# A tile layer whose two normalisations, affine step and signs share one stage, and whose sort has tie terms and row bases added by TensorE

## The chip, the cores and the metric

The kernel runs on one core of a Trainium2 chip (trn2). The metric is the device time of one execution in microseconds (us), lower is better. A core has five engines that run their own instruction streams: TensorE (PE, with its weight loads shown as PEld), VectorE (DVE), ScalarE (ACT), GpSimd (POOL) and SyncE (SP, which issues most DMAs). They wait for one another by semaphores. The profiler writes one record for each instruction of one execution.

## The reference, cut to what matters

The model is an audio tower of four layers on 16 sequences of 371 tokens with 128 channels. Each layer adds an attention block and a feed-forward block to the residual `h`. The change is in the feed-forward block of the third layer (called the tile layer here), and in two normalisations of the second layer, where some of its work is done ahead.

```python
h = h + _L2_ffn_ref(_layernorm(h, axis=-1), gamma, beta, Wd, ...)

def _layernorm(x, axis=-1, eps=1e-05):
    return (x - mean(x)) / sqrt(var(x) + eps)

def _L2_ffn_ref(x, gamma, beta, Wd, spline_bases, spline_slopes, Wu, scale):
    mu = x.mean(-1, keepdims=True)
    var = ((x - mu) ** 2).mean(-1, keepdims=True)
    xn = (x - mu) * rsqrt(var + EPS) * gamma + beta      # a second normalisation, of a normalised x
    xf = xn.reshape(N, D)
    tile_sigs = sign(Wd.mean(axis=1))                    # 64 tiles x 128 channels
    cluster_sigs = sign(tile_sigs.reshape(8, 8, D).mean(1))
    in_sigs = sign(xf)
    best_c = argmax(in_sigs @ cluster_sigs.T, axis=-1)   # first of equal scores wins
    tile_scores = (in_sigs @ tile_sigs.T).reshape(N, 8, 8)
    sc = tile_scores[best_c]
    tidx = best_c * 8 + argmax(sc, axis=-1)              # one of 64 tiles for each token
    ...                                                  # the tile's two matrices and spline
    return x + y.reshape(B, S, D)
```

## The kernel before

Activations lie channel by token: 128 partitions (channels) by 6144 tokens (16 sequences padded to 384), in fp32, in `h` and `xn`. The program is a list of stages. Each stage opens a block in which every engine has its own program, and a stage starts when all engines have left the one before, so the stages follow one another in time and what a stage costs is the time from its first to its last instruction.

A normalisation stage (`norm_stage`, L135) goes over the tokens in six chunks of W = 1024 columns. For each chunk TensorE subtracts the mean (L161, a matmul with a centring matrix into one of three PSUM pairs `cen`), ScalarE squares (L189), TensorE averages the squares over the channels (L170, into the one PSUM pair `var`), ScalarE takes the logarithm of the variance plus eps (L199) and the exponential of minus half of it (L202), and VectorE multiplies the centred chunk by the result (L213). TensorE may overwrite a `cen` pair three chunks later, when VectorE has read it, and `var` when the logarithm has read it. `ln3b` (with a scale, a shift and a residual, L215 and L218) and `ln4` are such stages of the second layer.

The tile layer (`tiles_layer`, L2726) runs `ln6` (h to xn), `ln6b` (xn to `xf`), then `route_stage` and `sort_stage`, then `scatter_stage`, which writes the tokens in sorted order to memory. Before it `load_stage` issues the layer's constants from SP.

`route_stage` (L2242) does the affine step on all 6144 columns (L2277), takes the signs of the tokens in two instructions (L2280, L2282), loads the 64 tile matrices in four quarters of 16 through two buffers (L2261), sums each (L2286), and makes the signs of the 64 tiles and 8 clusters (`sigs`, 72 columns). POOL fills small constants.

`sort_stage` (L2308): for each of the 48 groups of 128 tokens TensorE multiplies the signs with `sigs` (L2347, 72 columns, seven groups to a PSUM bank); ScalarE copies the seven banks to `sc` (L2368). VectorE then picks the tile: it makes keys that prefer the lower number at a tie (score times 8 or 64 minus the number, L2387 and L2392), takes the maximum, adds 65536 to the tiles of the best cluster (L2398), takes the maximum again (L2399) and writes a one where the key equals it (L2400). `one` is bf16 and lies by tile, 48 groups side by side, so in the order of `key` (group, tile) its elements are 96 bytes apart. A running sum along it (L2403) and twelve matmuls of 512 columns (L2357, L2358) rank the tokens in their tiles in six PSUM banks, while VectorE works out the number of 128-row blocks of each tile and each tile's first row `offset` (L2407 to L2416), adds it bank by bank (L2427), multiplies by `one` (L2430), and sums over the tiles (L2431): that is the row of each token.

## Time and profile before

| what | us |
|---|---|
| three runs: lowest, median, highest | 4899.17, 4902.63, 4907.45 |
| the profiled execution: own time, span | 4898.67, 4896.9 |
| `load_stage` of the tile layer, SP's first and last issue | 3281.96, 3290.60 |
| `ln6`: first matmul, end of the last multiplication | 3291.48, 3321.05 |
| `ln6b`: first matmul, end of the last multiplication | 3321.39, 3349.66 |
| `route_stage`: first and last instruction of VectorE | 3350.00, 3380.48 |
| `sort_stage`: first matmul, last instruction of VectorE | 3381.03, 3446.71 |
| `scatter_stage`: first transpose | 3447.25 |

The times after the first two lines count from the start of the span. The part that the change touches lasts from 3291 to 3447, 3% of the span. Busy shares of the whole span (PE 82%, VectorE 56%, ScalarE 46%) say nothing on it: each stage has its own bound, and an engine that is idle in one stage can do no work of the next.

### The profile page before, as it was taken

The page shows a single profiled execution, that of the slowest core. Times are in us where ns is not written, and L with a number is a line of the kernel's source. Part 1 is how long each engine was busy: PE and PEld are TensorE (multiplying, and loading weights), DVE is VectorE, ACT ScalarE, POOL GpSimd, SP SyncE. Part 2 cuts the span into 40 slices and gives each one's busy share as a digit, 9 for nine tenths or more (in the row PEclk, how much of TensorE's full clock was granted, in tenths as well). Part 3 has the DMA queues.
Part 4 walks back from the last instruction along what each step waited for, and adds up shares of the span by engine and source line. Part 5 has one row for each costly group of instructions (what it writes and reads, how often), then busy time and mean ns, then how long its engine had stood idle before and what let it go on. Part 6 is the DMA issues. An engine that isn't in the chain of part 4 may idle for free. (4 is left out here: it accounts for less than half of the span.)

```text
span 4896.9 us, 79258 instructions
## 1 busy us (share of the span) xinstructions
PE 4000.5 (82%) x23175; PEld 2477.9 (51%) x23175; DVE 2754.1 (56%) x8262; ACT 2243.4 (46%) x5399; POOL 1146.0 (23%) x1644
## 2 busy tenths in 40 slices
PE   7999995788885999889999999983277777488595
PEld 4555552333333555446666666651266666256353
DVE  0566665344433222446666666646399999265464
ACT  2565553233443333244454454533277777144242
POOL 0333330100002600612222222210411111400635
PEclk8999997687876999889999999996699999698797
DMA  3300000222210211210000000001111111100233
GB/s 111 130 0 0 0 0 0 50 52 50 56 26 16 82 35 35 68 49 1 1 1 1 1 1 1 1 11 34 42 49 49 48 48 45 44 1 1 82 87 91
DMA packets 258520, 171.58 MB, mean 35 GB/s; under 512 B 126529, under 2 KB 237555, under 8 KB 257139
## 3 DMA queue, kind: packets, MB, share of 16 engines
q1 hardware_dynamic: 221410, 113.04, 8.2%
q0 software_dynamic: 20736, 48.07, 3.3%
q10 hardware_dynamic: 16128, 7.35, 0.5%
q8 instruction: 137, 2.24, 0.2%
q14 instruction: 109, 0.89, 0.1%
HBM read 110.89 MB, written 73.71 MB: 38 GB/s over the span
## 5 line engine op out<-in xcount | busy, mean ns | idle before, releaser
L2625 ACT ACTIVATE spl_line<-spl_hn,spl_dicept,spl_dslope 128x128 f32<-128x128 f32 x1008 | 399.9, 480 | 89.3 <-ACT spl_y L2613 58.0
L2584 PE MATMUL psum<-spl_table,spl_part 128*128 128x128 f32 x3584 | 420.4, 276 | 0.0
L2584 PEld LDWEIGHTS psum<-spl_table,spl_part 128*128 128x128 f32 x3584 | 411.1, 193 | 0.2 <-issue 0.2
L2680 DVE SCALAR_TENSOR_TENSOR spl_part<-spl_hn,spl_line 128x128 f32<-128x128 f32 x1792 | 371.1, 283 | 0.1
L1803 PE MATMUL psum<-at_both 128*128 128x128 f32 (+2 forms) x1536 | 329.7, 358 | 0.2 <-DVE at_bent L1924 0.2
L1096 DVE TENSOR_REDUCE at_qk<-psum 128x2 f32<-128x742 f32 x192 | 178.5, 931 | 266.4 <-PE psum L958 265.3
L438 POOL TENSOR_SCALAR at_probs<-at_probs,at_inverse 128x371 f32<-128x371 f32 x384 | 218.9, 589 | 394.4 <-DVE at_inverse L594 394.4
L1947 POOL TENSOR_SCALAR at_probs<-at_probs,at_inverse 128x128 f32<-128x128 f32 (+2 forms) x384 | 193.9, 517 | 468.0 <-DVE at_inverse L1911 460.3
L1803 PEld LDWEIGHTS psum<-at_both 128*128 128x128 f32 x1536 | 246.0, 190 | 111.0 <-issue 56.1
L555 ACT ACTIVATE at_probs<-at_probs,at_negmax 128x371 f32<-128x371 f32 x384 | 228.8, 597 | 157.5 <-DVE at_negmax L583 157.5
L1840 ACT ACTIVATE at_both<-psum 128x256 f32<-128x256 f32 (+2 forms) x192 | 114.6, 597 | 403.1 <-DVE at_both L1889 403.1
L1465 PE MATMUL psum<-moe,ex_xT 128*128 x480 | 270.0, 645 | 0.6 <-DVE ex_lin L1554 0.3
L1567 DVE TENSOR_TENSOR ex_hid<-psum,ex_silu 128x512 f32<-128x512 f32 x120 | 83.0, 692 | 309.9 <-PE psum L1471 309.9
L605 DVE COPY at_probsT<-psum 128x768 f32<-128x768 f32 x192 | 183.9, 958 | 129.6 <-PE psum L498 128.5
L583 DVE CUSTOM_DVE_ANT_0 at_probs<-psum,w_shut 128x371 f32<-128x371 f32 x384 | 191.7, 537 | 95.7 <-PE psum L481 95.6
L1036 ACT ACTIVATE at_probsT<-psum 128x742 f32<-128x742 f32 (+1 forms) x192 | 151.1, 789 | 177.5 <-PE psum L978 177.3
L2542 POOL DMA_INDIRECT spl_table<-in_tile_rows,table_row x112 | 107.1, 956 | 532.1 <-ACT spl_y L2613 524.7
L1433 PEld LDWEIGHTS psum<-moe,ex_hT 128*128 128x128 f32 x1440 | 179.1, 191 | 95.8 <-issue 94.2
L1385 POOL DMA_INDIRECT part_x<-moe_xtok,moe_row x192 | 188.0, 979 | 146.8 <-POOLq L2864 88.9
L1433 PE MATMUL psum<-moe,ex_hT 128*128 x1440 | 213.9, 285 | 4.1 <-ACT ex_hT L1494 1.1
L1916 DVE COPY at_probsT<-psum 128x768 f32<-128x768 f32 (+2 forms) x192 | 131.4, 684 | 146.4 <-PE psum L1819 146.3
L2670 DVE TENSOR_SCALAR spl_line<-spl_hn,spl_dslope,spl_dicept 128x128 f32<-128x128 f32 x784 | 210.8, 356 | 4.2 <-ACT spl_hn L2606 3.8
(404 smaller groups left out, 8792.7 us busy)
## 6 DMA issues: line engine op xcount, KB each, us to landing
ex_xs<-part_x SPq DMA_DIRECT2D x240, 64.0 KB, 1.9
part_y<-ex_y SPq DMA_DIRECT2D x240, 64.0 KB
flat_qkv<-at_tok SPq DMA_DIRECT2D x48, 256.0 KB, 2.0
at_flat<-flat_qkv SPq DMA_DIRECT2D x96, 100.0 KB, 2.4
part_x<-in_zeros SPq DMA_DIRECT2D x17, 512.0 KB, 11.5
sorted_x<-in_zeros SPq DMA_DIRECT2D x14, 512.0 KB, 26.1
spl_xs<-sorted_x SPq DMA_DIRECT2D x112, 64.0 KB, 1.7
sorted_y<-spl_y ACTq DMA_DIRECT2D x112, 64.0 KB, 1.5
```

Of the source, the lines that this page charges most:

```text
L438: ins = nc.gpsimd.tensor_scalar(prow, prow, inverse[:, s % RING, e:e + 1], 1.0, ALU.mult, ALU.mult)
L555: nc.scalar.activation(prow, prow, ACT.Exp, scale=-1.0, bias=negmax[:, s % RING, e:e + 1], accum_out=rowsum[:, s % RING, e:e + 1]).then_in ...
L583: nc.vector.tensor_tensor_reduce(probs[:, s % RING, e, 0:T], S[s % 2][:, e, 0:T], chip.shut[:, 2 * P - t * P:2 * P - t * P + T], -1.0, 3e3 ...
L1385: nc.gpsimd.indirect_dma_start(chip.part_x[h], bass.IndirectOffsetOnAxis(ap=moe.row[:, j:j + 1], axis=0), moe.xtok[:, j // 2, :], None).th ...
L1433: mm = nc.tensor.matmul(Y[:, 0:P], hT[:, n % 2, f * P:(f + 1) * P], down, start=(f == 0), stop=(f == F - 1))
L1465: nc.tensor.matmul(A[n % 2][:, :], xT[:, n % 2, :], first).then_inc(gate_done, 1)
L1803: mm = nc.tensor.matmul(SU[:, e, 0:(j + 1) * P], both[:, q % 2, j, e, (u - j) * P:(u - j + 1) * P], both[:, q % 2, j, e, near(j):CH], star ...
L1947: ins = nc.gpsimd.tensor_scalar(prow, prow, inverse[:, r % RING, e:e + 1], 1.0, ALU.mult, ALU.mult)
L2584: mm = nc.tensor.matmul(Y[k % 2][:, 0:P], part[:, k % 2, g, :], table[:, k, P:2 * P], start=(at == 0), stop=(at == GRID - 1))
L2625: nc.scalar.activation(line[:, k % 2, g, :], hn[:, k % 2, :], ACT.Identity, scale=dslope[:, k % 2, g:g + 1], bias=dicept[:, k % 2, g:g + 1 ...
L2670: ins = nc.vector.tensor_scalar(line[:, j, g, :], hn[:, j, :], dslope[:, j, g:g + 1], dicept[:, j, g:g + 1], ALU.mult, ALU.add)
L2680: nc.vector.scalar_tensor_tensor(out=part[:, j, g, :], in0=hn[:, j, :], scalar=g / GRID, in1=line[:, j, g, :], op0=ALU.is_ge, op1=ALU.mult ...
```

## The change

`ln6`, `ln6b` and most of `route_stage` become one stage, `tile_norm_stage`. It uses that a centred, normalised chunk has mean zero and variance v/(v+eps), so the factor of the second normalisation comes from the same variance: a second logarithm and exponential in ScalarE (with scale 1+eps and bias eps squared) give it, and VectorE multiplies the same centred chunk twice, into `xn` and into `xf`. The affine step and the two instructions of the signs follow chunk by chunk, one chunk behind. The sums of the tile matrices are made earlier: `ln3b` loads all 64 in four DMAs without waits, and `ln4` sums a quarter on VectorE ahead of each of its chunks 1 to 4. In `sort_stage` the scores come out of TensorE as keys: `sigs` is scaled by 64 and 8, and a matmul of one row first writes minus the number into each bank. `one` is written in its own order, and it is now `key` that is read with steps of 256 bytes. The number of blocks comes from rounding in three short instructions. The first rows come from six more matmuls of one row into the ranking banks, and VectorE multiplies a bank by `one` straight away, writing `key` in steps of 256 bytes.

```diff
+def tile_norm_stage(nc, chip, src, dst, twice):
...
+            for n in range(N):
+                if n + 1 < N:
+                    square(n + 1)
+                act.wait_ge(averaged, n + 1)
+                if n >= 2:
+                    act.wait_ge(scaled_twice, n - 1)
+                nc.scalar.activation(rstd[:, n % 2, :].rearrange("p (k c) -> p k c", k=2), var, ACT.Ln,
+                                     bias=chip.eps[:, 0:1]).then_inc(logged, 1)
+                nc.scalar.activation(rstd2[:, n % 2, :].rearrange("p (k c) -> p k c", k=2), var, ACT.Ln,
+                                     bias=chip.eps_squared[:, 0:1], scale=1.0 + EPS).then_inc(logged_twice, 1)
+                act.wait_ge(logged, n + 1)
+                nc.scalar.activation(rstd[:, n % 2, :], rstd[:, n % 2, :], ACT.Exp, scale=-0.5).then_inc(rooted, 1)
+                act.wait_ge(logged_twice, n + 1)
+                nc.scalar.activation(rstd2[:, n % 2, :], rstd2[:, n % 2, :], ACT.Exp,
+                                     scale=-0.5).then_inc(rooted_twice, 1)
...
+            def signs(n):
+                cols = slice(n * W, (n + 1) * W)
+                dve.wait_ge(scaled_twice, n + 1)
+                nc.vector.tensor_scalar(twice[:, cols], twice[:, cols], chip.f2_gamma[:, 0:1], chip.f2_beta[:, 0:1],
+                                        ALU.mult, ALU.add).then_inc(affine, 1)
+                if n >= 2:
+                    dve.wait_ge(signed, n - 1)
+                dve.wait_ge(affine, 2 * n + 1)
+                nc.vector.tensor_scalar(pos_sig[:, n % 2, :], twice[:, cols], 0.0, None, ALU.is_gt).then_inc(affine, 1)
+                dve.wait_ge(affine, 2 * n + 2)
+                nc.vector.scalar_tensor_tensor(out=chip.in_sigs[:, cols], in0=twice[:, cols], scalar=0.0,
+                                               in1=pos_sig[:, n % 2, :], op0=ALU.is_lt,
...
+            for n in range(N):
+                cols = slice(n * W, (n + 1) * W)
+                dve.wait_ge(rooted, n + 1)
+                nc.vector.tensor_tensor(halves(dst[:, cols]), cen[n % 3], halves(rstd[:, n % 2, :]),
+                                        ALU.mult).then_inc(scaled, 1)
+                dve.wait_ge(rooted_twice, n + 1)
+                nc.vector.tensor_tensor(halves(twice[:, cols]), cen[n % 3], halves(rstd2[:, n % 2, :]),
+                                        ALU.mult).then_inc(scaled_twice, 1)
+                if n >= 1:
+                    signs(n - 1)
+            signs(N - 1)
...
+            for b in range(NBANK):
+                n0, n1 = b * PER_BANK, min((b + 1) * PER_BANK, NTILE)
+                wide = (n1 - n0) * SIGS
+
+                nc.tensor.matmul(chip.bank[b][:, 0:wide], chip.ones_bf[0:1, :], chip.tile_bias[0:1, 0:wide],
+                                 start=True, stop=False)
+                for n in range(n0, n1):
+                    mm = nc.tensor.matmul(chip.bank[b][:, (n - n0) * SIGS:(n - n0 + 1) * SIGS],
+                                          chip.in_sigs[:, n * P:(n + 1) * P], chip.sigs[:, :], start=False,
+                                          stop=(n == n1 - 1))
+                mm.then_inc(scored, 1)
...
                 nc.tensor.matmul(chip.bank[g][:, :], chip.ones_bf[:, :], upto[:, tiles, :], start=True, stop=False)
-                nc.tensor.matmul(chip.bank[g][:, :], chip.not_before[:, :], one[:, tiles, :], start=False,
+                nc.tensor.matmul(chip.bank[g][:, :], chip.not_before[:, :], one[:, tiles, :], start=False, stop=False)
+            pe.wait_ge(step, 11)
+            for g in range(RBANKS):
+                nc.tensor.matmul(chip.bank[g][:, :], chip.blocks_row[0:1, :],
+                                 first_blk[0:1, :].unsqueeze(1).broadcast_to([1, RB, TILES]), start=False,
                                  stop=True).then_inc(ranked, 1)
...
-            then(nc.vector.scalar_tensor_tensor(out=keyc[:, :, :], in0=sc[:, :, TILES:SIGS], scalar=float(CLUSTERS),
-                                                in1=row(chip.minus_tile[:, 0:CLUSTERS], cl), op0=ALU.mult, op1=ALU.add))
...
-            then(nc.vector.scalar_tensor_tensor(out=key[:, :, :], in0=sc[:, :, 0:TILES], scalar=float(TILES),
-                                                in1=row(chip.minus_tile[:, :], big), op0=ALU.mult, op1=ALU.add))
...
-            then(nc.vector.tensor_tensor(one[:, :, :], key[:, :, :], best[:, :].unsqueeze(2).broadcast_to(big),
-                                         ALU.is_equal))
+            by_tile = [P, TILES, NTILE]
+            then(nc.vector.tensor_tensor(one_t[:, :].rearrange("p (t n) -> p t n", t=TILES),
+                                         key[:, :, :].rearrange("p n t -> p t n"),
+                                         best[:, :].unsqueeze(1).broadcast_to(by_tile), ALU.is_equal))
...
+            then(nc.vector.tensor_scalar(nblk[:, :], chip.bank[RBANKS][:, 0:TILES], 1.0 / P, (P - 1.0) / (2 * P),
+                                         ALU.mult, ALU.add))
+            then(nc.vector.tensor_scalar(nblk[:, :], nblk[:, :], ROUND, None, ALU.add))
+            then(nc.vector.tensor_scalar(nblk[:, :], nblk[:, :], -ROUND, None, ALU.add))
...
-                nc.vector.tensor_tensor(key[:, tiles, :], chip.bank[g][:, :].rearrange("p (n t) -> p n t", t=TILES),
-                                        row(offset[:, :], [P, RB, TILES]), ALU.add).then_inc(placed, 1)
+                nc.vector.tensor_tensor(key[:, tiles, :].rearrange("p n t -> p t n"),
+                                        chip.bank[g][:, :].rearrange("p (n t) -> p t n", t=TILES),
+                                        one[:, tiles, :].rearrange("p n t -> p t n"), ALU.mult).then_inc(placed, 1)
             dve.wait_ge(placed, RBANKS)
-            then(nc.vector.tensor_tensor(key[:, :, :], key[:, :, :], one[:, :, :], ALU.mult))
...
+def load_tile_constants(nc, sp, chip, dram):
+
+    rows = dram["tile_rows"].rearrange("(t p) c -> p t c", p=P)
+    for k in range(4):
+        tiles = slice(k * TILES // 4, (k + 1) * TILES // 4)
+        sp.dma_start(chip.tile_wd[:, tiles, :], rows[:, tiles, 0:P]).then_inc(chip.tile_wd_in, 16)
...
+def make_tile_constants(nc, dve, chip, n):
+
+    if 1 <= n <= 4:
+        tiles = slice((n - 1) * TILES // 4, n * TILES // 4)
+        dve.wait_ge(chip.tile_wd_in, 64)
+        nc.vector.tensor_reduce(chip.tile_sums[:, tiles], chip.tile_wd[:, tiles, :], AX.X,
+                                ALU.add).then_inc(chip.tile_summed, 1)
...
-    chip.minus_tile = later("minus_tile", [P, TILES])
```

The first place is VectorE from the second normalisation of the tile layer to the sums of the tile matrices. `xnT` is `xn`, `xfT` is `xf`, and the buffers of a normalisation stage are named `ln` or `ln6b`. Before:

```order
L213 TENSOR_TENSOR xfT<-psum,ln6b_rstd 128x1024 x6
L137 UNCONDITIONAL_BRANCH
L2271 UNCONDITIONAL_BRANCH
L2274 CAST not_before<-w_not_before 128x128
L2277 TENSOR_SCALAR xfT<-xfT,w_f_gamma,w_f_beta 128x6144
L2280 TENSOR_SCALAR route_pos_sig<-xfT 128x6144
L2282 SCALAR_TENSOR_TENSOR in_sigs<-xfT,route_pos_sig 128x6144
L2286 TENSOR_REDUCE route_wsum<-route_wd 128x16 x4
```

The same place of the change, from the last of the short instructions that make `sigs` to the second chunk's signs:

```order
L2351 TENSOR_SCALAR sigs<-ln_above 128x8
L2373 TENSOR_TENSOR xnT<-psum,ln_rstd 128x1024
L2376 TENSOR_TENSOR xfT<-psum,ln_rstd 128x1024
L2373 TENSOR_TENSOR xnT<-psum,ln_rstd 128x1024
L2376 TENSOR_TENSOR xfT<-psum,ln_rstd 128x1024
L2359 TENSOR_SCALAR xfT<-xfT,w_f_gamma,w_f_beta 128x1024
L2364 TENSOR_SCALAR ln_pos_sig<-xfT 128x1024
L2366 SCALAR_TENSOR_TENSOR in_sigs<-xfT,ln_pos_sig 128x1024
L2373 TENSOR_TENSOR xnT<-psum,ln_rstd 128x1024
L2376 TENSOR_TENSOR xfT<-psum,ln_rstd 128x1024
L2359 TENSOR_SCALAR xfT<-xfT,w_f_gamma,w_f_beta 128x1024
L2364 TENSOR_SCALAR ln_pos_sig<-xfT 128x1024
```

The three instructions over 6144 columns became eighteen over 1024 between the multiplications, and the four sums are gone from here.

The second place is the end of the ranking on TensorE in `sort_stage`. Before:

```order
L2358 MATMUL psum<-sort_one,not_before 128x512
L2357 MATMUL psum<-sort_upto,ones_bf 128x512
L2358 MATMUL psum<-sort_one,not_before 128x512
L2357 MATMUL psum<-sort_upto,ones_bf 128x512
L2358 MATMUL psum<-sort_one,not_before 128x512
L2361 MATMUL psum<-sort_diag,w_average 128x128
```

The same place of the change:

```order
L2437 MATMUL psum<-sort_one,not_before 128x512
L2436 MATMUL psum<-sort_upto,ones_bf 128x512
L2437 MATMUL psum<-sort_one,not_before 128x512
L2440 MATMUL psum<-sort_first_blk,blocks_row 128x512 x6
L2444 MATMUL psum<-sort_diag,w_average 128x128
```

A bank was complete with each second matmul; now all six banks are completed one after another behind the twelfth.

## Rows read from the trace of the kernel before

**Rows 1.** Timeline of `ln6`: start, us, engine, line, tiles, count, idle before.

```profile
3291.48 6.60 PE L161 MATMUL psum<-hT,w_centre 128*128 128x512 f32 x8 [10.39 <-PEq L2883]
...
3302.07 1.22 DVE L213 TENSOR_TENSOR xnT<-psum,ln_rstd 128x1024 f32<-128x1024 f32 x1 [20.39 <-ACT ln_rstd L202]
...
3303.27 1.11 ACT L199 ACTIVATE ln_rstd<-psum,w_eps 128x1024 f32<-128x1024 f32 x1 [0.32 <-PE psum L170]
...
3304.41 1.06 ACT L202 ACTIVATE ln_rstd<-ln_rstd 128x1024 f32<-128x1024 f32 x1
...
3305.38 1.02 ACT L189 ACTIVATE ln_sq<-psum 128x1024 f32<-128x1024 f32 x1
```

**Rows 2.** Timeline of `route_stage`, and the first matmul of `sort_stage`.

```profile
3350.10 2.73 POOL L2266 MEMSET not_first<- 128x3072 bf16 x1
3350.14 5.91 DVE L2277 TENSOR_SCALAR xfT<-xfT,w_f_gamma,w_f_beta 128x6144 f32<-128x6144 f32 x1
...
3356.08 3.52 DVE L2280 TENSOR_SCALAR route_pos_sig<-xfT 128x6144 bf16<-128x6144 f32 x1
3359.63 6.56 DVE L2282 SCALAR_TENSOR_TENSOR in_sigs<-xfT,route_pos_sig 128x6144 bf16<-128x6144 f32 x1
...
3381.03 3.04 PE L2347 MATMUL psum<-sigs,in_sigs 128*128 128x72 bf16 x48 [34.86 <-PEq L2242]
```

**Rows 3.** Timeline of `sort_stage` up to the ranking.

```profile
3381.64 3.43 ACT L2368 ACTIVATE sort_sc<-psum 128x504 f32<-128x504 f32 x7 [31.94 <-PE psum L2347]
3385.10 0.56 DVE L2387 SCALAR_TENSOR_TENSOR sort_keyc<-sort_sc,w_minus_tile 128x384 f32<-128x384 f32 x1 [4.62 <-ACT sort_sc L2368]
...
3386.88 3.36 DVE L2392 SCALAR_TENSOR_TENSOR moe<-sort_sc,w_minus_tile 128x3072 f32<-128x3072 f32 x1
...
3397.05 14.66 DVE L2400 TENSOR_TENSOR sort_one<-moe,sort_best 128x3072 bf16<-128x3072 f32 x1
```

**Rows 4.** Timeline of `sort_stage` from the last ranking matmul on.

```profile
3432.65 1.48 PE L2358 MATMUL psum<-sort_one,not_before 128*128 128x512 bf16 x1
...
3434.17 0.69 DVE L2427 TENSOR_TENSOR moe<-psum,sort_offset 128x512 f32<-128x512 f32 x1 [1.87 <-PE psum L2358]
3434.89 7.82 DVE L2430 TENSOR_TENSOR moe<-moe,sort_one 128x3072 f32<-128x3072 f32 x1
```

**Rows 5.** VectorE's groups by shape: tiles, shapes, count, busy us, mean ns.

```profile
L218 DVE SCALAR_TENSOR_TENSOR hT<-xnT,w_a_beta,hT 128x1024 f32<-128x1024 f32 x6 | 7.7, 1285 | 0.2
...
L701 DVE TENSOR_SCALAR fp_t<-fp_t 128x1536 f32<-128x1536 f32 x4 | 3.8, 960 | 0.1
...
L326 DVE TENSOR_SCALAR w_a_wT<-w_a_wT,sn_root 128x1024 f32<-128x1024 f32 x1 | 0.7, 746 | 0.0
```

**Rows 6.** Engines by stretch: busy us (count) of each, granted clock, DMA share, GB/s.

```profile
3303.00:3320.00 17.00, 13.02 (x29) 4.99 (x28) 5.37 (x6) 13.79 (x14) 0.00 (x0) 1.00 0.00 0
...
3381.00:3385.00 4.00, 3.04 (x48) 2.89 (x48) 0.00 (x0) 3.36 (x7) 0.00 (x0) 0.50 0.02 4
```

**Rows 7.** Timeline of SP while it issues the tile layer's constants.

```profile
3282.82 0.42 SPq L2887 DMA_DIRECT2D w_minus_tile<-in_minus_tile  x1
```

**Rows 8.** Timeline of VectorE in `ln4`.

```profile
1497.36 1.22 DVE L213 TENSOR_TENSOR xnT<-psum,ln_rstd 128x1024 f32<-128x1024 f32 x1 [2.21 <-ACT ln_rstd L202]
1501.18 1.23 DVE L213 TENSOR_TENSOR xnT<-psum,ln_rstd 128x1024 f32<-128x1024 f32 x1 [2.60 <-ACT ln_rstd L202]
```

**Rows 9.** Instructions on the buffers of the tile matrices, and time to landing.

```profile
L2286 DVE TENSOR_REDUCE route_wsum<-route_wd x4: 2275/2282/2287, 3366.1 to 3377.0; 128x16 f32<-128x2048 f32 x4
...
DMA to landing us min/median/max: 5.6/6.0/8.2
```

**Rows 10.** One line on TensorE: bf16 matmuls by width, ns min, median, max.

```profile
L1219 PE MATMUL psum<-rt_upto,rt_ones_bf x6: 267/344/634, 1547.1 to 4535.0; 128*128 128x128 bf16 x2, 128*128 128x192 bf16 x2, 128*128 128x512 bf16 x1, 128*128 128x384 bf16 x1
```

**Rows 11.** VectorE's groups by shape: a strided bf16 write, a strided fp32 read.

```profile
L1264 DVE TENSOR_TENSOR rt_one<-rt_key,rt_keymax 128x384 bf16<-128x384 f32 x4 | 8.3, 2068 | 0.1
...
L1309 DVE TENSOR_REDUCE rt_place<-rt_ranked_key 128x96 f32<-128x768 f32 x2 | 2.9, 1458 | 0.1
```

More of the change, by code:

```diff
@@ L151, in norm_stage, with _ @@
         cen, var = chip.pairs[0:3], chip.pairs[3]
+        if on_sync is not None:
+            @block.sync
+            def _(sp):
+                on_sync(sp)
         minus_mean = chip.centre if centre is None else centre
@@ L208, in _ @@
                 cols = slice(n * W, (n + 1) * W)
+                if between is not None:
+                    between(dve, n)
                 dve.wait_ge(rooted, n + 1)
@@ L2280, in _ @@
-            nc.vector.tensor_scalar(pos_sig[:, :], xg, 0.0, None, ALU.is_gt).then_inc(step, 1)
+            nc.vector.tensor_scalar(chip.sigs[:, t], above[:, t], float(TILES), None, ALU.mult)
             dve.wait_ge(step, 3)
-            nc.vector.scalar_tensor_tensor(out=chip.in_sigs[:, :], in0=xg, scalar=0.0, in1=pos_sig[:, :],
-                                           op0=ALU.is_lt, op1=ALU.subtract).then_inc(step, 1)
-            for k in range(4):
-                dve.wait_ge(loaded[k % 2], 16 * (k // 2 + 1))
-                nc.vector.tensor_reduce(wsum[:, k * QUARTER:(k + 1) * QUARTER], wd[:, k % 2, :, :], AX.X,
-                                        ALU.add).then_inc(summed, 1)
```

180 lines of the change are left out of this document (108 added, 72 removed).

## The prediction

> **What bounds the kernel now.** I first read the timeline of the part that changes, since stages follow one another and each microsecond that a stage loses or gains is one of the program. In `ln6` [rows 1] VectorE starts its first multiplication 10.59 us after the first matmul, and from then on waits for ScalarE: of a chunk, ScalarE does a square (1.02), a logarithm (1.11) and an exponential (1.06) while VectorE does one multiplication (1.22). `ln6b` repeats this. In `route_stage` only VectorE works, and the loads are waited for. From the first matmul of `ln6` (3291.48) to that of `sort_stage` (3381.03) it is 89.55 us [rows 1, 2]. In `sort_stage` the chain is ScalarE's copies, then VectorE's keys and its 14.66 us write of `one` [rows 3], then twelve ranking matmuls, during which VectorE's block counts are hidden, then a multiplication of 7.82 us [rows 4].
>
> **The merged stage.** The first multiplication needs the exponential, which now stands behind a second logarithm: 10.59 + 1.11 + 0.03 = 11.73 us after the first matmul [rows 1]. ScalarE's chunk is 1.02 + 2 x 1.11 + 2 x 1.06 = 5.36, with short gaps 5.45. VectorE's chunk is two multiplications of 1.22, the affine step, a comparison and a combining instruction. By shape [rows 5], the affine step with pointer scalars over 1024 columns is 0.75; the comparison, between 0.96 for 1536 and the slope, 0.69; the combination 6.56 x 1024 / 6144 and its fixed part, 1.23 (1.28 in the nearest row): 5.1, with gaps 5.3. So ScalarE sets the pace by a little, and VectorE hides behind it. TensorE does not: its eight matmuls take 3.5 us of 5.45, and in `ln6`, where it was busy 13.0 of 17 us, the granted clock stayed at 1.00 (2.4 GHz) [rows 6]; that it does so with less to do is an assumption, priced in the bounds. A `cen` pair is free 1.25 us after the second exponential, filled 1.9 later, and ScalarE comes to it 5.4 after that exponential; `var` is filled 2.0 after the second logarithm, and two exponentials and a square (3.2) stand between: neither wait is on the path.
> Four such periods bring the multiplication of chunk 4 to 11.73 + 21.8 = 33.5. From there VectorE works without a pause, since signs lag a chunk: four multiplications (4.9) and three sets of signs (3 x 2.67 = 8.0), 13 gaps of 0.03: 13.3. End at 46.8, the next stage's first matmul 0.55 later: 47.4 instead of 89.55, **-42.2**. VectorE's nine short instructions ahead of the loop (casts and `sigs`, over 504 columns or fewer) hide in the 11.7 us ahead of the first multiplication; without that cover they would cost 2 to 3 us, by an estimate of 0.2 to 0.3 each. POOL's fills hide there too. Bounds for the stage: 45 (ScalarE overlaps the ends of its instructions, as it did by 0.1) to 53 (1 us more for each chunk, if PSUM reads of the engines or a clock of 1.2 GHz hold up `var`).
>
> The affine step took 5.91 us for what the comparison did in 3.52; POOL's fill of 2.73 us began 0.04 us earlier [rows 2], so I take 2.4 of it as waiting. The Trainium skill, "SBUF — State Buffer", section "Who interferes with whom", says that a VectorE instruction in a two-port mode and a GpSimd instruction block one another entirely, whoever comes second. The rows agree: 5.91 - 2.73 is near 3.2. By a sixth of the old row instead, an affine step would be 0.98, and the three in the tail would add 0.7.
>
> **Work moved ahead.** SP issues one constant less, 0.47 us from issue to issue [rows 7], and the stage waits for SP's last: **-0.5**. Two more constants at the program's start lie beside 40 us of convolution: 0. In `ln4` VectorE was idle for 2.21 or 2.60 us ahead of each multiplication [rows 8], where now four sums of 2.28 stand [rows 9]: 0.1 late twice, **+0.2** (0 to 2). Ahead of them is a wait for 4 MB, issued at the start of `ln3b`; one quarter landed in 5.6 to 8.2 us [rows 9], so four in at most 33. The first sum's turn comes about 41 us after the issue, by `ln6`'s length (3291.48 to 3321.05, 29.6 us) and the first multiplication's end 11.8 us into a stage [rows 1]. What queues behind that wait is every multiplication of `ln4`.
>
> **Scores.** Seven matmuls of one row and up to 504 columns come in. Before, 48 matmuls took 3.04 us [rows 2], 0.44 a bank, at a granted clock of 0.50 (1.2 GHz) [rows 6], after 34.86 us without a matmul [rows 2]. TensorE will be idle for some 12 us in the merged stage's tail, so I keep that clock. The like of the new matmul took 0.63 for 512 and 0.27 for 128 columns [rows 10], 0.96 ns a column: 0.45 each, behind one another. A bank then takes 0.9 us, above ScalarE's 0.49 for its copy [rows 3], and TensorE sets the end: 7 x 0.9 + 0.7 for the last copy = 7.0 after the first matmul, not 4.07: **+3.0** (+1.4 with columns at half the price, to +3.3).
>
> **Keys.** Two instructions drop, 0.60 and 3.39 with their gaps [rows 3]: **-4.0**.
>
> **Writing `one`.** 14.66 us for 3072 elements [rows 3] is 4.7 ns each; a plain one over 3072 takes 3.36 (L2392), 1.04 each. The bf16 write in 96-byte steps is what differs, and the small write of the routers agrees (2068 ns for 384, 5.0 each, [rows 11]). Now the write is plain and an fp32 read steps by 256 bytes. Such a read took 1458 ns for 768 (1.7 each) in runs of 8 [rows 11]; the bf16 read in the old multiplication, in runs of 64, 7.82 for 3072 (2.5 each) [rows 4]. Runs are 48 here; I take 2.5: 7.8 us, **-6.8** (3.36 to 14.66: -11.3 to 0).
>
> **After the ranking.** Before, the last ranking matmul starts at 3432.65 and the multiplication ends at 3442.71: 10.06 us [rows 4]. Now the twelfth matmul (1.48) is followed by one-row matmuls; the first bank is ready about 0.5 later, the others every 0.45, faster than VectorE takes them: 1.95. Then six multiplications of 512 elements with PSUM read and `key` written in 256-byte steps. No row shows an fp32 write of this kind. Bounds: 0.69, if steps cost nothing [rows 4]; 0.16 + 512 x 0.0049 = 2.65 as for the bf16 writes. Nearest in element size (4 bytes) and step is the strided fp32 read, in direction the bf16 write; I take the longer of the read prices, 2.5 ns each, 1.44: 1.95 + 6 x 1.47 = 10.8, **+0.7** (-3.8 to +7.9). The block counts shrink on VectorE but were hidden behind twelve matmuls and still are: 0.
>
> [...]
>
> **Sum.** -42.2 - 0.5 + 0.2 + 3.0 - 4.0 - 6.8 + 0.7 = -49.6. The profiled execution took 4898.67, 4.0 under the median of 4902.63 and 0.5 under the lowest run; 4849.1 on its scale (the span of 4896.9 and 1.8 around it), **4853** on the median's.
>
> **Rivals.**
> 1. *The fp32 write in steps costs what the bf16 write costs.* For it: both go to another line each time, and 4.7 and 5.0 ns are two rows of one kind. Against: their elements are half as wide, and the two reads show that prices of one direction differ by half. Six multiplications of 2.65: +7.2 over the forecast, 4860.
> 2. *fp32 steps are free, or nearly.* Against: 1458 ns where a plain 768 would take 0.96. Both parts fall to 3.36 and 0.69: -4.4 and -4.5, 4844.
> 3. *The merged stage does less than it says*: with two engines at 5.3 and 5.4 us, waits that hit the other's turn could lengthen a chunk to half their sum more, 8 us. Then 6 x 2.6 = 16 more, 4869. Against: three `cen` pairs, and a lag of a chunk for the signs.
> 4. *Slower: the load that `ln4` now waits for.* Every microsecond that the 4 MB land after the first sum's turn delays `ln4`, VectorE's queue and everything behind. It decides from 49.6 us late on, some 92 us after the issue, 46 GB/s; at 100 us late the time is 4953. Against: 1 MB in 5.6 us is 187 GB/s [rows 9], and `ln3b` and `ln4` moved nothing themselves.
>
> **How the numbers follow.** Forecast 47%, rival 1 27%, rival 2 15%, rival 3 7%, rival 4 2%, and 2% for no change at all in the total by causes I don't see. The range takes in the forecast's stage bounds, the two prices of the steps and the spread of the runs (8 us): 4843 to 4864. A change of 0.2% (9.8 us) is about what can be told from none: faster 0.96, same 0.02, slower 0.02.
>
> **What would show it.** One stage of about 47 us between the constants and the first score matmul, ScalarE without pauses in its middle and VectorE in its tail; `one` at 7.8 us; the six multiplications at 1.4 each; score matmuls over 6 us; `ln4` longer by under 1 us. Wrong would be the forecast if VectorE waits for `cen` or `rooted` in the tail, if a multiplication takes over 2 us, or if `ln4` waits for its DMA.

## The result, and the profile after

The changed kernel takes 4839.65 us (median of four runs, 4835.67 to 4845.43) against 4905.04 beside it: ratio 0.9869, 95% interval 0.9852 to 0.9886. It is 1.3% faster; the forecast was 4853, and the time lies below the range of 4843 to 4864. The profiled execution took 4838.97 us, with a span of 4837.1.

The timeline of the changed kernel, from the first matmul of the merged stage to the first transpose of `scatter_stage` (start, us, engine, line, tiles, count, idle before):

```profile
3287.29 5.80 PE L2284 MATMUL psum<-hT,w_centre 128*128 128x512 f32 x8 [9.90 <-PEq L2989]
...
3297.94 1.22 DVE L2373 TENSOR_TENSOR xnT<-psum,ln_rstd 128x1024 f32<-128x1024 f32 x1 [5.86 <-ACT ln_rstd L2325]
...
3298.74 1.02 ACT L2310 ACTIVATE ln_sq<-psum 128x1024 f32<-128x1024 f32 x1
3299.65 1.12 ACT L2320 ACTIVATE ln_rstd<-psum,w_eps 128x1024 f32<-128x1024 f32 x1
3300.64 1.13 ACT L2322 ACTIVATE ln_rstd<-psum,w_eps_squared 128x1024 f32<-128x1024 f32 x1
...
3302.75 1.22 DVE L2373 TENSOR_TENSOR xnT<-psum,ln_rstd 128x1024 f32<-128x1024 f32 x1 [2.46 <-ACT ln_rstd L2325]
...
3303.53 1.04 ACT L2310 ACTIVATE ln_sq<-psum 128x1024 f32<-128x1024 f32 x1
...
3307.73 1.22 DVE L2373 TENSOR_TENSOR xnT<-psum,ln_rstd 128x1024 f32<-128x1024 f32 x1
3308.86 1.22 DVE L2376 TENSOR_TENSOR xfT<-psum,ln_rstd 128x1024 f32<-128x1024 f32 x1
3310.00 0.80 DVE L2359 TENSOR_SCALAR xfT<-xfT,w_f_gamma,w_f_beta 128x1024 f32<-128x1024 f32 x1
3310.84 0.69 DVE L2364 TENSOR_SCALAR ln_pos_sig<-xfT 128x1024 bf16<-128x1024 f32 x1
3311.56 1.23 DVE L2366 SCALAR_TENSOR_TENSOR in_sigs<-xfT,ln_pos_sig 128x1024 bf16<-128x1024 f32 x1
3312.71 1.22 DVE L2373 TENSOR_TENSOR xnT<-psum,ln_rstd 128x1024 f32<-128x1024 f32 x1
...
3331.25 0.57 PE L2423 MATMUL psum<-tile_bias,ones_bf 1*128 1x504 bf16 x1 [12.95 <-PEq L2244]
3331.76 0.60 PE L2426 MATMUL psum<-sigs,in_sigs 128*128 128x72 bf16 x7
3332.29 0.59 PE L2423 MATMUL psum<-tile_bias,ones_bf 1*128 1x504 bf16 x1
...
3339.20 0.55 DVE L2467 TENSOR_REDUCE sort_best<-sort_sc 128x48 f32<-128x384 f32 x1 [8.47 <-ACT sort_sc L2451]
...
3347.16 5.34 DVE L2478 TENSOR_TENSOR sort_one<-moe,sort_best 128x3072 bf16<-128x3072 f32 x1
...
3372.15 1.48 PE L2436 MATMUL psum<-sort_upto,ones_bf 128*128 128x512 bf16 x1
...
3373.43 1.48 PE L2437 MATMUL psum<-sort_one,not_before 128*128 128x512 bf16 x1
...
3375.55 5.35 DVE L2504 TENSOR_TENSOR moe<-psum,sort_one 128x512 f32<-128x512 f32 x6 [13.57 <-PE psum L2440]
...
3385.43 7.93 PE L2539 MATMUL psum<-w_ident,xfT 128*128 128x128 f32 x48 [7.13 <-PEq L2385]
```

Read the starts, stage by stage. The merged stage lasts from 3287.29 to 3331.25, 43.96 us where 89.55 stood [rows 1, 2]. From chunk 2 on VectorE's first multiplications have no idle time ahead and follow each other at 4.98 to 5.05: VectorE is full. ScalarE has no idle time there either, but its chunk takes 4.79 (from one square, 3298.74, to the next, 3303.53), so it draws ahead by 0.2 us a chunk. Which of the two paces the stage is tested below. The scores take 7.95 us to VectorE's first instruction (3331.25 to 3339.20). `one` takes 5.34 instead of 14.66 [rows 3], and from the last ranking matmul to the end of the multiplications it is 7.47 (3373.43 to 3380.90) instead of 10.06 [rows 4]. All together 98.14 us stand where 155.77 were (3291.48 to 3447.25, from the table and the rows of before): 57.6 less.

| term | forecast | this profile |
|---|---|---|
| merged stage | -42.2 | -45.6 |
| scores | +3.0 | +3.9 |
| keys | -4.0 | -4.0 |
| writing `one` | -6.8 | -9.3 |
| after the ranking | +0.7 | -2.6 |
| sum of the part | -49.3 | -57.6 |

### The profile page after: what moved, and what is told of

Its sections match the earlier page's. It is cut to its first block and busy times, and to the rows that moved or that the text cites. A ratio compares the mean times of both kernels' runs of the same rounds, so it can differ in the third digit from the quotient of the medians.

```text
span 4837.1 us, 79167 instructions
## 1 busy us (share of the span) xinstructions
PE 3984.9 (82%) x23140; PEld 2469.6 (51%) x23140; DVE 2728.4 (56%) x8276; ACT 2233.9 (46%) x5391; POOL 1144.8 (24%) x1645
```

## The experiments

**The changed kernel again, and the kernel before twice more.** The medians differ by 65 us and the part by 58, so first the rest.

> The changed kernel once more, unaltered, in five rounds. Theory (three terms of the sum were mis-sized: the merged stage by 3.4 us, the strided fp32 read by 2.5, the six multiplications by 3.3; and the rest of the 65 us between the medians is spread over stages that the change does not touch and differs from run to run): the part from the first matmul of the merged stage to the first transpose of scatter_stage is again 98 us, the stages before and behind it lie somewhere else than last time by 1 to 4 us, and the ratio is 0.9865 to 0.9885 (55 to 65 us). Rival (the change also shortens something outside that part): the merged stage begins again 4 us earlier than in the kernel before, by the same stages, and the ratio stays at 0.9869 or less.

> The kernel before the change once more, for a second profile. Theory (the part from ln6 to scatter_stage is the same in each execution, 155.8 us, and what lies outside it differs from one execution to the next by several us): 155.5 to 156, and outside 4741 to 4750 us, where the five profiles of kernels with the change have 4737 to 4744. Rival (the change also shortens the rest by some 6 us): outside 4746 or more in this profile as well, and the same in a third.

> The kernel before the change, for a third profile. Two profiles of it gave 155.8 and 155.5 us for the part that changes and 4741 to 4742 for the rest, eight of kernels with the change 4737 to 4744 for the rest, but the medians of the timed runs differ by 62 to 65 us where the part explains 58. Theory (the rest only drifts, and the two profiled executions of before fell low): rest 4743 to 4750 this time. Rival (profiled executions of before always lie at 4741 to 4742): then the 4 to 5 us are not seen in a profile, and their place stays open.

The times were 4840.74 (ratio 0.9871, 0.9855 to 0.9888), and for single runs of the kernel before 4899.47 and 4901.49. From the starts in the timelines and the spans:

| profile | part that changes | the rest |
|---|---|---|
| before, three times | 155.77, 155.52, 155.46 | 4741.1, 4742.2, 4744.2 |
| changed, twice | 98.14, 97.54 | 4739.0, 4744.4 |
| eight other kernels with the change that leave the rest alone | differs | 4736.7 to 4743.4 |

The part repeats within 0.6 us, and the rest moves by up to 7.7 between executions of the same instructions: the first matmul of the merged stage lay at 3287.29 once and at 3294.35 once. The ten profiles with the change have a mean rest of 4740.0, the three of before 4742.5. The means of all timed runs (4903.5 over 27, 4840.6 over 8) differ by 63.0, with a standard error of 1.3. The part explains 57.7 of them (the means of its profiles), and 5 are placed by no profile. The third profile of before, with 4744.2, is higher than the other two, as drift would have it, but not by enough: whether drift holds all of the 5 us stays open. The expectations held for the part (97.54, 155.52 and 155.46) and for the rest of before (4742.2 and 4744.2); the merged stage's start moved by 7 us instead of the 1 to 4 expected. Of the 23 timed runs of before whose granted clock is on record one by one, the five shortest have a mean clock of 0.902 or 0.903 and the five longest 0.899 to 0.901, so a part of the drift may be TensorE's clock; no run tests that.

**What paces the merged stage.** One edit lightens ScalarE, another VectorE. First ScalarE, without the second factor (waits for it are left out or wait for the first):

```diff
...
-                nc.scalar.activation(rstd2[:, n % 2, :].rearrange("p (k c) -> p k c", k=2), var, ACT.Ln,
-                                     bias=chip.eps_squared[:, 0:1], scale=1.0 + EPS).then_inc(logged_twice, 1)
...
-                nc.scalar.activation(rstd2[:, n % 2, :], rstd2[:, n % 2, :], ACT.Exp,
-                                     scale=-0.5).then_inc(rooted_twice, 1)
...
-                nc.vector.tensor_tensor(halves(twice[:, cols]), cen[n % 3], halves(rstd2[:, n % 2, :]),
+                nc.vector.tensor_tensor(halves(twice[:, cols]), cen[n % 3], halves(rstd[:, n % 2, :]),
```

> The second logarithm and the second exponential are left out (the second multiplication takes the first factor; the output changes). Theory (VectorE's 5.05 us for a chunk set the pace of the merged stage and ScalarE only its filling): the first multiplication comes 1.0 to 1.1 us earlier, 9.6 after the first matmul, the multiplications still follow each other at 5.05, and the stage is 1 to 2 us shorter, 42 to 43. Rival, as forecast (ScalarE sets the pace with 5.4 for a chunk): a chunk loses 2.1 on ScalarE, VectorE's 5.1 takes over, and the stage is about 1.1 + 4 x 0.35 = 2.5 shorter. Rival 2 (neither: the wait for PSUM sets it): VectorE's own idle time in the middle stays.

The timeline of that kernel, VectorE's first multiplications and the end of the stage:

```profile
3288.56 5.77 PE L2284 MATMUL psum<-hT,w_centre 128*128 128x512 f32 x8 [9.90 <-PEq L2983]
...
3298.32 1.22 DVE L2368 TENSOR_TENSOR xnT<-psum,ln_rstd 128x1024 f32<-128x1024 f32 x1 [4.98 <-ACT ln_rstd L2323]
...
3301.76 1.22 DVE L2368 TENSOR_TENSOR xnT<-psum,ln_rstd 128x1024 f32<-128x1024 f32 x1 [1.08 <-ACT ln_rstd L2323]
...
3306.74 1.22 DVE L2368 TENSOR_TENSOR xnT<-psum,ln_rstd 128x1024 f32<-128x1024 f32 x1
...
3330.26 0.57 PE L2417 MATMUL psum<-tile_bias,ones_bf 1*128 1x504 bf16 x1 [14.16 <-PEq L2244]
```

The stage is 41.70, 2.26 less, between what the theory (1 to 2) and the rival (2.5) gave: 0.89 ahead of the first multiplication (9.76 after the first matmul, not 10.65) and 1.37 to the second (3.44, not 4.81). After that the interval is 4.98 again, with two of ScalarE's five instructions gone. Behind the first two chunks ScalarE does not set the pace. The intervals tell the theories apart, which the 2.26 alone would not. The time was 4834.43.

Then VectorE, without the affine step (and without the wait that follows it):

```diff
-                nc.vector.tensor_scalar(twice[:, cols], twice[:, cols], chip.f2_gamma[:, 0:1], chip.f2_beta[:, 0:1],
-                                        ALU.mult, ALU.add).then_inc(affine, 1)
...
```

> The affine step of the six chunks is left out (the signs are taken of the normalised values; the output changes). Theory (VectorE sets the pace): 0.83 less a chunk on VectorE, 4.2; then ScalarE's 4.8 takes over in the middle, 0.25 less for each of four chunks, and the tail after the last exponential loses 2 to 2.5 affine steps, so that the stage falls from 44.0 to 41 to 41.5. Rival (ScalarE sets the pace, as forecast): the middle stays, and only the tail loses three affine steps, 2.5: 41.5. The two are told apart by the start-to-start time of the second multiplications in the middle: 4.8 after 5.05 by the theory, no change by the rival.

The timeline of that kernel, VectorE's second multiplications and one of its first:

```profile
3291.16 5.26 PE L2284 MATMUL psum<-hT,w_centre 128*128 128x512 f32 x8 [9.90 <-PEq L2986]
...
3302.41 1.21 DVE L2373 TENSOR_TENSOR xfT<-psum,ln_rstd 128x1024 f32<-128x1024 f32 x1
...
3307.22 1.21 DVE L2373 TENSOR_TENSOR xfT<-psum,ln_rstd 128x1024 f32<-128x1024 f32 x1
...
3310.89 1.23 DVE L2370 TENSOR_TENSOR xnT<-psum,ln_rstd 128x1024 f32<-128x1024 f32 x1 [0.60 <-ACT ln_rstd L2325]
...
3312.03 1.21 DVE L2373 TENSOR_TENSOR xfT<-psum,ln_rstd 128x1024 f32<-128x1024 f32 x1
...
3331.40 0.57 PE L2420 MATMUL psum<-tile_bias,ones_bf 1*128 1x504 bf16 x1 [9.75 <-PEq L2244]
```

The interval falls from 4.98 and 5.05 to 4.81, ScalarE's, and VectorE now waits 0.60 for it in each of these chunks. The stage falls to 40.24 (time 4836.58), under the 41 to 41.5 that theory and rival gave. Its opening matmuls took 5.26, like the 5.18 of the second profile of the changed kernel, whose stage was 43.35; against that one it is 3.1 less. So VectorE sets the pace of the changed kernel from chunk 2 on, and ScalarE would take over 0.2 us a chunk below it.

**What strided elements cost.** Sixteen instructions on dead buffers, one after the other:

> Sixteen VectorE instructions are added behind the table row at the end of sort_stage, each waiting for the one ahead, on buffers that are dead by then; they compute nothing that is used. Eleven of 3072 elements with fp32 inputs unless said: 1 plain; 2 bf16 write in 96-byte steps, runs of 64 (the old write of `one`); 3 fp32 write in 192-byte steps, runs of 64; 4 fp32 write in 256-byte steps, runs of 48; 5 fp32 write in 256-byte steps, runs of 8; 6 bf16 write in 96-byte steps, runs of 8; 7 bf16 read in 96-byte steps, runs of 64; 8 the same in runs of 8; 9 fp32 read in 256-byte steps, runs of 8; 10 fp32 read in 192-byte steps, runs of 64; 11 fp32 read and fp32 write both in 256-byte steps. Then five of 512: 12 PSUM read and SBUF written plainly; 13 PSUM read in 256-byte steps; 14 fp32 write in 256-byte steps; 15 both; 16 PSUM plain and a bf16 operand in 16-byte runs. Theory (the type and the direction set the price): 1 3.36; 2 and 6 14 to 15; 3, 4 and 5 3.4 to 5.3, far under 14; 7 and 8 7.8; 9 and 10 5.3; 11 5.3 to 6; 12 0.69, and the 0.2 that 15 lies above it come from one of 13 and 14. Rival 1 (the length of the runs sets the price, as 1.7 in runs of 8 and 2.5 in runs of 64 had it): 8 and 9 5.3, 7 and 10 7.8, 6 and 5 shorter than 2 and 3. Rival 2 (an SBUF write in steps costs 4.7 ns whatever the type, and the six multiplications were cheap only because they read PSUM): 3, 4 and 5 14 to 15.

The timeline of the added instructions, of which eleven are shown, in the order of the list (1, 2, 3, 4, 5, 7, 9, 11, 13, 15, 16):

```profile
3382.17 3.36 DVE L2532 TENSOR_TENSOR sort_sc<-moe,sort_best 128x3072 f32<-128x3072 f32 x1
3385.56 14.66 DVE L2533 TENSOR_TENSOR sort_one<-moe,sort_best 128x3072 bf16<-128x3072 f32 x1
3400.26 5.30 DVE L2534 TENSOR_TENSOR sort_sc<-moe,sort_best 128x3072 f32<-128x3072 f32 x1
3405.60 5.37 DVE L2535 TENSOR_TENSOR moe<-sort_sc,sort_best 128x3072 f32<-128x3072 f32 x1
3411.00 5.36 DVE L2536 TENSOR_TENSOR moe<-sort_sc,sort_best 128x3072 f32<-128x3072 f32 x1
...
3431.06 7.83 DVE L2538 TENSOR_TENSOR moe<-sort_sc,sort_one 128x3072 f32<-128x3072 f32 x1
...
3446.69 5.36 DVE L2540 TENSOR_TENSOR sort_sc<-moe,sort_best 128x3072 f32<-128x3072 f32 x1
...
3457.41 5.37 DVE L2542 TENSOR_TENSOR sort_sc<-moe,sort_best 128x3072 f32<-128x3072 f32 x1
...
3463.55 0.69 DVE L2544 TENSOR_TENSOR sort_sc<-psum,sort_sc 128x512 f32<-128x512 f32 x1
...
3465.33 1.02 DVE L2546 TENSOR_TENSOR moe<-psum,sort_sc 128x512 f32<-128x512 f32 x1
3466.39 0.69 DVE L2547 TENSOR_TENSOR sort_sc<-psum,sort_one 128x512 f32<-128x512 f32 x1
```

Plain is 3.36. An fp32 write in steps costs 5.30 to 5.37 (1.7 ns each), in steps of 192 and 256 bytes and in runs of 8, 48 and 64; an fp32 read costs 5.29 and 5.36, and both in one instruction cost no more. A bf16 read in 96-byte steps costs 7.83 (2.5), a bf16 write 14.66 (4.8); their twins in runs of 8 took 7.73 and 14.64. So the two rivals are out. A PSUM read in steps is free (0.69, as plain), the strided fp32 write of 512 takes 1.02, and a bf16 operand in runs of 16 bytes is free as well (0.69).

One rival the probe leaves: its bf16 steps are all of 96 bytes and its fp32 steps of 192 or 256, so the step could set the price and not the type. A router of the model tells in part; its bf16 buffer lies by expert, 96 elements to each, and is written and read in steps of 192 bytes. From VectorE's timeline in the second profile of before, plain, written and read:

```profile
4522.77 0.56 DVE L1260 TENSOR_TENSOR rt_key<-rt_lg,rt_top 128x384 f32<-128x384 f32 x1
...
4524.54 2.08 DVE L1264 TENSOR_TENSOR rt_one<-rt_key,rt_keymax 128x384 bf16<-128x384 f32 x1
4526.65 0.85 DVE L1265 SCALAR_TENSOR_TENSOR rt_lg<-rt_one,rt_lg 128x384 f32<-128x384 bf16 x1
```

Above a plain instruction the bf16 write costs 4.0 ns an element here and 3.7 in 96-byte steps, the fp32 write 0.6 in the same 192 bytes: for writes the type sets the price. The bf16 read costs 0.8 above plain (0.6 to 0.8 over the four such instructions), close to the fp32 read (0.6) and far from the 1.5 of the bf16 read in 96-byte steps. So a bf16 read is not dear in every step, and whether an fp32 read in 96-byte steps would be is not shown.

The Trainium skill, "Advanced Engine Details and Errata", section "Memory Cachelines", has lines of 16 bytes, a penalty where each access goes to another line, and full speed where following ones stay in it. The last row of the probe agrees. The section adds that the tolerance for strides depends on the type. For writes the rows agree (1.7 ns for fp32, 4.8 for bf16); for reads they do not decide it.

**The six multiplications in the other order.** `one` in 96-byte steps, PSUM and `key` in order:

```diff
-                nc.vector.tensor_tensor(key[:, tiles, :].rearrange("p n t -> p t n"),
-                                        chip.bank[g][:, :].rearrange("p (n t) -> p t n", t=TILES),
-                                        one[:, tiles, :].rearrange("p n t -> p t n"), ALU.mult)
+                nc.vector.tensor_tensor(key[:, tiles, :],
+                                        chip.bank[g][:, :].rearrange("p (n t) -> p n t", t=TILES),
+                                        one[:, tiles, :], ALU.mult)
```

> The six multiplications behind the ranking in group order: PSUM and `key` contiguous, `one` read in 96-byte steps, as one multiplication did it before the change. Theory (the bf16 read in steps costs 2.5 ns an element, while PSUM read and fp32 written in 256-byte steps cost 1.4 with everything): 1.3 to 1.45 us for each, 8 us for the six instead of 5.35, 2.5 to 3 us longer to the end of the multiplications. Rival (steps cost the same whoever takes them, or the short instructions of 512 elements are cheaper for another reason, such as the PSUM operand): 0.9 each, no change.

```profile
3372.83 8.10 DVE L2504 TENSOR_TENSOR moe<-psum,sort_one 128x512 f32<-128x512 f32 x6 [13.57 <-PE psum L2440]
```

In VectorE's timeline of that kernel, above, the six take 8.10, not 5.35; the time from the ranking to the transpose grows by 2.75, as the theory said (time 4840.52). That is near what the forecast gave the changed order (8.8): it put the price of the bf16 read on an fp32 write.

**The scores.** The one-row matmuls moved into TensorE's idle time at the end of the merged stage; and, separately, TensorE kept busy there by 56 matmuls that nobody reads.

```diff
...
+            pe.wait_ge(scaled_twice, N)
+            pe.wait_ge(logged_twice, N)
+            for b in range(-(-NTILE // PER_BANK)):
+                wide = (min((b + 1) * PER_BANK, NTILE) - b * PER_BANK) * SIGS
+                nc.tensor.matmul(chip.bank[b][:, 0:wide], chip.ones_bf[0:1, :], chip.tile_bias[0:1, 0:wide],
+                                 start=True, stop=False)
...
-                nc.tensor.matmul(chip.bank[b][:, 0:wide], chip.ones_bf[0:1, :], chip.tile_bias[0:1, 0:wide],
-                                 start=True, stop=False)
```

> The seven one-row matmuls that put the tie terms into the score banks are issued at the end of the merged stage, behind VectorE's last multiplication, when TensorE has nothing else to do, and no longer between the score matmuls. Theory (a bank of scores takes 1.06 us instead of 0.44 because of the one-row matmul of 0.53 ahead of each, at a granted clock of 0.50): from the first score matmul to VectorE's first instruction 4.1 to 4.4 us instead of 7.95, merged stage as long as before, kernel 3.6 to 3.9 us faster than the changed kernel. Rival (the score matmuls themselves have become slower, by accumulating or because ScalarE reads the same banks): 6 us or more, under 2 us faster.

The timeline with the matmuls moved:

```profile
3323.60 3.03 PE L2308 MATMUL psum<-tile_bias,ones_bf 1*128 1x504 bf16 x7 [7.11 <-DVE xfT L2385]
...
3329.44 3.04 PE L2431 MATMUL psum<-sigs,in_sigs 128*128 128x72 bf16 x48 [2.81 <-PEq L2244]
...
3333.52 0.55 DVE L2472 TENSOR_REDUCE sort_best<-sort_sc 128x48 f32<-128x384 f32 x1 [4.60 <-ACT sort_sc L2456]
```

4.08 us from the first score matmul to VectorE, and the part is 94.32, 3.5 shorter than the mean of the two profiles of the changed kernel. Apart, the two kinds take 0.43 and 0.43 a bank; alternating they took 0.53 and 0.53. The score matmuls still accumulate and ScalarE still reads their banks, so the rival is out; what it is in the alternation that costs 0.1 is not shown. By time no gain is shown: 4838.42 (4830.94 to 4847.81), where 3.6 to 3.9 under the changed kernel was expected.

> 56 matmuls of 512 columns on constants, whose results nobody reads, keep TensorE busy in the tail of the merged stage, where it was idle for 13 to 15 us. Theory (the scores run at a granted clock of 0.50 because of that idle time, and the price of the one-row matmul and of the 72-column ones is that of the clock): granted clock 1.00 in the scores, from the first score matmul to VectorE's first instruction 4.3 to 5 us instead of 7.95 (ScalarE's copies of 0.59 then set it), ranking as before at 15.6 us, since 20 us without a matmul lie ahead of it. Rival (the clock falls within the scores anyway, or what costs is not columns but a fixed part): 7 us or more.

Engines by stretch with the idle time filled (length, then busy us of PE, PEld, DVE, ACT, POOL, granted clock, DMA share, GB/s):

```profile
3336.00:3339.00 3.00, 3.00 (x35) 1.58 (x36) 0.00 (x0) 2.11 (x4) 0.00 (x0) 0.96 0.01 3
3339.00:3342.00 3.00, 2.53 (x22) 1.35 (x22) 0.00 (x0) 1.87 (x4) 0.00 (x0) 0.50 0.00 0
```

Between the theories: the scores start at the upper clock level (1.00, 2.4 GHz) and take 0.64 us a bank (1.06 at the lower), but after 3 us the granted clock is 0.50. Ahead of the scores TensorE had been busy with the added matmuls from 3323.66 to 3335.69 at a granted clock of 1.00 and had paused for 0.30; the pause ahead of the added ones was 2.52. What made the clock fall here is not shown. The scores take 6.14, 1.8 less, and the added matmuls, which ran to 3335.69, lengthened the stage by 1.9; the time is 4840.48, no gain.

**The ranking matmuls in tile order.** Both operands read eight neighbours at a time:

```diff
-                nc.tensor.matmul(chip.bank[g][:, :], chip.ones_bf[:, :], upto[:, tiles, :], start=True, stop=False)
-                nc.tensor.matmul(chip.bank[g][:, :], chip.not_before[:, :], one[:, tiles, :], start=False, stop=False)
+                nc.tensor.matmul(chip.bank[g][:, :], chip.ones_bf[:, :], upto_tn[:, :, tiles], start=True, stop=False)
+                nc.tensor.matmul(chip.bank[g][:, :], chip.not_before[:, :], one_tn[:, :, tiles], start=False, stop=False)
...
```

> The twelve ranking matmuls and the one-row ones read `upto`, `one` and `first_blk` in tile order (eight neighbouring elements of 16 bytes at a time, then a step of 96 bytes) instead of one element in each 96 bytes; the multiplications then read PSUM in order. Theory (the 1.28 us from one ranking matmul to the next is the price of a moving operand read in 96-byte steps, 2.5 ns a column, since the one-row matmuls of 512 columns follow each other at 0.43 at the same clock): the twelve take 5.2 to 6 us instead of 15.6, the block counts (2.8 us) still end before them, and the kernel is 9 to 10.5 us faster than the changed kernel, 4829 to 4831 on the scale of its median. Rival 1 (the granted clock of 0.50 or the accumulation in PSUM sets the 1.28): still 15.6 us, same time. Rival 2 (every jump costs a line, runs do not help): 10 to 15.6 us, 0 to 5 us faster.

Its timeline:

```profile
3361.46 0.62 PE L2438 MATMUL psum<-sort_upto,ones_bf 128*128 128x512 bf16 x1
3361.88 0.63 PE L2439 MATMUL psum<-sort_one,not_before 128*128 128x512 bf16 x1
...
3366.07 1.47 PE L2442 MATMUL psum<-sort_first_blk,blocks_row 1*128 1x512 bf16 x6
```

Engines by stretch, of that kernel while the matmuls run (columns as above):

```profile
3361.00:3365.00 4.00, 3.66 (x10) 1.44 (x11) 2.24 (x10) 0.00 (x0) 0.00 (x0) 0.50 0.00 0
```

And of the changed kernel:

```profile
3359.00:3376.00 17.00, 16.77 (x16) 2.10 (x17) 2.58 (x11) 0.00 (x0) 0.00 (x0) 0.50 0.00 0
```

From matmul to matmul it is 0.42 instead of 1.28 (3372.15 to 3373.43 above), at a granted clock of 0.50 (1.2 GHz) in both: the stride set the 1.28. The twelve take 4.6 us, not 15.5, and less than the 5.2 to 6 expected; the last three, behind 3365, follow each other at 0.21 to 0.32. The part is 87.05, 10.8 less. By time it is 4832.67, 8.1 under the changed kernel on the same chip (ratio to before 0.9857, 0.9841 to 0.9874); that is 1 less than the 9 to 10.5 expected, within the drift of the rest.

**Rival 4's load.** The four loads issued in `ln4` itself:

> The four tile matrices' load is issued by ln4 itself instead of ln3b, the stage before: the case of rival 4. Theory (the load landed about 18 us after its issue in the changed kernel, and the first sum's turn comes some 11 us after the first matmul of ln4): ln4's first sum waits 5 to 10 us, everything behind it is later by that, and one can read from this that the load's 24 us of slack are what makes it free in the changed kernel. Rival (the sums have slack of their own, or the load is faster with nothing beside it): ln4 longer by under 2 us.

```profile
1504.05 2.29 DVE L2907 TENSOR_REDUCE tile_sums<-tile_wd 128x16 f32<-128x2048 f32 x1 [5.69 <-DMA tile_wd<-in_tile_rows]
```

VectorE's timeline, above, shows it idle for 5.69 us ahead of the first sum, until the DMA. From its first matmul to that of the next stage `ln4` takes 36.6 us instead of 29.1. The first sum starts 16.7 us after the load's issue; in the changed kernel its turn comes 41.5 us after it, and it waits for nothing. The cover is real and is what the early issue buys. The time of this one run is 4847.94.

**Both gains together.**

> The two edits together that gained by themselves: ranking matmuls in tile order (it took 11 us from the part of the profile that changes) and the tie terms put into the banks at the end of the merged stage (3.5 us). Theory (the two lie one behind the other on the same chain, and neither hides the other): first matmul of the merged stage to first transpose of scatter_stage 83 to 84 us instead of 97.8, the kernel 13 to 15 us faster than the changed kernel, 4824 to 4829. Rival (the block counts or the clock of TensorE take a part of it back): 86 us or more.

In its timeline the first matmul is at 3287.16 and the transpose here:

```profile
3370.55 6.79 PE L2546 MATMUL psum<-w_ident,xfT 128*128 128x128 f32 x48 [8.49 <-PEq L2394]
```

The part is 83.39, as expected: the two add up, to 14.4 less than the changed kernel's 97.8. The time is 4827.57 (4825.30 to 4835.49) against 4905.36, ratio 0.9847 (0.9833 to 0.9860), the lowest of the kernels here and within the 4824 to 4829 expected; by the ratios it is 11 to 12 us under the changed kernel, whose interval it still touches.

## Why the prediction was right in its direction and wrong in its time

- **The merged stage: the overlap was right, the leader wrong, the size off by 3.4.** The step that failed is "ScalarE's chunk is ... with short gaps 5.45", and VectorE's "with gaps 5.3". There are no gaps between instructions that don't depend on each other: the second multiplication starts 1.13 after a first of 1.22, a logarithm 0.99 after one of 1.12. Only the two instructions of the signs, each of which reads what the one ahead wrote, wait for its end. ScalarE's chunk is then 4.8, VectorE's 5.0, and the engine that "hides behind it" is the one that leads. Of the 3.4, the four chunks make 2.0 (19.8 instead of 21.8) and the tail 0.3. The other 1.1 lies ahead of the first multiplication (10.65 instead of 11.73), and 0.8 of it has nothing to do with gaps: the opening matmuls took 5.80 instead of 6.60, since the granted clock rose from 0.50 to 1.00 sooner (from 4 to 6 us behind the first matmul it is 0.93 instead of 0.53). That differs between executions (5.18 in the second profile, whose stage is 43.35). The lower bound of 45 named the overlap and counted it too low. "ScalarE without pauses in its middle", named as a sign, came true and told nothing, since both engines are without pauses there.
- **Work moved ahead: right.** SP's first to last issue takes 8.16 instead of 8.64, `ln4` 29.13 instead of 29.00. The affine step takes 0.80 for 1024 columns with POOL idle, near the 0.75 and not the 0.98.
- **Scores: right, 0.9 short.** A bank takes 1.06, not 0.9, since the two kinds of matmul take 0.1 longer each when they alternate. (By its own 0.96 ns a column the one-row matmul of 504 is 0.48, not 0.45; that makes 0.2 of the 0.9.)
- **Keys: right**, -4.0.
- **Writing `one`: mis-sized by 2.5.** The step that failed is "Runs are 48 here; I take 2.5", the row of the bf16 read in 96-byte steps. The fp32 read of 1458 ns [rows 11], 1.7 ns at the other end of the choice, was the same type; the length of the runs, by which I chose, plays no part.
- **After the ranking: the sign was wrong, by 3.3.** The step that failed is "I take the longer of the read prices, 2.5 ns each, 1.44", again the bf16 read. PSUM costs nothing, `one` costs nothing in runs of 16 bytes, and the fp32 write makes 1.02; the six, which overlap, take 0.89 each.
- **Rival 1** fell (5.3, not 14.66, for the same write), and **rival 2** named the right direction: not free, but a third of what the bf16 write costs. **Rival 3** did not occur. **Rival 4** was priced soundly: the load of at most 33 us takes 16.7, and the first sum's turn comes 41.5 after the issue. None of the prediction's three signs of being wrong occurred: all look for something slower, and the misses that mattered lay on the other side.
- **The rest.** With the measured terms the sum is 58 instead of 49.6, 4845 on the scale of the median: inside the range, at its lower end. The further 5 us of the timed runs (63.0 less the 57.7 that the profiles place) belong to no term, and with them the time falls below the range; the three profiles of before and ten of kernels with the change differ by 2.5 in the rest, whose spread is 7.7. One constant less and the sums in `ln4` explain 0.4 of it. This stays open.

## What to carry to other kernels

Price a strided access by its type, its direction and its step, from a row that shares all three, and look at each operand: here fp32 in steps of 192 bytes or more was cheap in both directions, a bf16 write in steps was the dearest, a bf16 read was dear in 96-byte steps, and eight bf16 neighbours together cost nothing. Where two engines come out within a few per cent of each other, count start to start from rows of independent instructions, not durations plus gaps; which of them leads decides what the next edit may gain. And read what a moving operand's layout costs on TensorE before putting its price on the clock: the largest single gain left here was in twelve matmuls that the change had not touched.

## What the runs showed of the hardware that was not expected

- On VectorE 3072 elements took 3.36 us plain, 5.3 with fp32 read or written in steps or both, 7.8 with a bf16 read in 96-byte steps, 14.7 with a bf16 write in 96-byte steps; steps of 192 and 256 bytes and runs of 8, 48 and 64 made no difference in fp32. A PSUM read in 256-byte steps cost nothing. In the router, with 192-byte steps, a bf16 write cost as much an element as with 96, and a bf16 read about half of what it cost above plain with 96.
- TensorE took 1.28 us for 512 bf16 columns in 96-byte steps and 0.42 for the same columns in runs of eight, both at a granted clock of 0.50.
- With the added matmuls, the granted clock fell to 0.50 within the scores, although it had been 1.00 through 12 us of matmuls without idle time and TensorE then paused for only 0.30 us.
- The cast of 128x128 ahead of the merged stage took 1.86 us beside POOL's fill, where the same cast took 0.24 in `route_stage` before POOL's; it ended 0.1 after the fill did.
